# Shared-expert tiles stored in an array of their own and merged into the output by one accumulating transfer

**Trace summary.** One profiled execution on the slowest core, in us unless ns is written; L12 is line 12 of the kernel. 1 busy time (PEld: TensorE's weight loads), 2 busy tenths in 40 slices (PEclk: granted clock), 3 DMA queues, 4 the chain that ended last, 5 costly groups with the idle time before them and its releaser, 6 DMA issues.

```text
span 1532.6 us, 25397 instructions
## 1 busy us (share of the span) xinstructions
PE 1371.2 (89%) x8884; PEld 963.4 (63%) x8884; DVE 835.1 (54%) x1669; ACT 598.4 (39%) x1313; POOL 376.6 (25%) x332
## 2 busy tenths in 40 slices
PE   5789989998999998778329999999999999999997
PEld 3346555665656566345329676767777677676776
DVE  4337555564656567278722365455554555455462
ACT  2246556564656667142101333333232322323321
POOL 0110101001010100007775223323233232333331
PEclk9989999999999999898559999999999999999999
DMA  7443414141432400654141698898987989889752
GB/s 302 101 106 79 98 44 111 36 111 44 104 77 62 111 16 8 258 194 141 56 141 30 188 311 256 240 328 247 307 264 234 336 246 298 271 249 314 234 147 28
DMA packets 83432, 257.88 MB, mean 168 GB/s; under 512 B 14176, under 2 KB 14560, under 8 KB 73952
## 3 DMA queue, kind: packets, MB, share of 16 engines
q1 hardware_dynamic: 61840, 212.77, 42.2%
q0 software_dynamic: 21456, 43.35, 13.4%
HBM read 186.99 MB, written 33.98 MB: 144 GB/s over the span
## 4 chain that ended last, share of the span: by engine, by line
PE 28%; DMA 17%; DVE 7%; issue 4%; POOL 2%; ACT 1%; POOLq 0%; DVEq 0%; SPq 0%; ACTq 0%
DMA out<-arena,slot_tok 9%; PE psum L1186 8%; PE psum L1226 8%; PE psum L1191 8%; DMA xe<-h_dram,slot_tok 6%; PE psum L1106 2%; PE psum L1175 1%; POOL slot_dram L1061 1%; PE psum L1205 1%; POOL out L1087 1%; DMA out<-arena 1%; DVE arena L1514 1%; DVE x_mod L1382 1%; DVE arena L1363 1%; DVE arena L1386 1%
## 5 line engine op out<-in xcount | busy, mean ns | idle before, releaser
L1186 PE MATMUL psum<-wbuf,arena 128*128 128x352 f32 x1024 | 325.5, 461 | 0.0
L751 DVE TENSOR_REDUCE arena<-psum 128x1 f32<-128x128 f32 (+7 forms) x256 | 192.1, 753 | 151.0 <-PE psum L639 148.4
L1186 PEld LDWEIGHTS psum<-wbuf,arena 128*128 128x128 f32 x1024 | 189.7, 190 | 87.7 <-issue 0.9
L712 ACT ACTIVATE arena<-psum,arena 128x128 f32<-128x128 f32 (+7 forms) x256 | 190.0, 742 | 114.0 <-DVE arena L751 110.3
L1323 ACT ACTIVATE arena<-psum 128x352 f32<-128x352 f32 x96 | 44.6, 465 | 464.9 <-PE psum L1186 316.2
L1492 DVE TENSOR_TENSOR guT_lo<-psum,guT_hi 128x256 fp32r<-128x256 f32 x192 | 59.3, 351 | 293.9 <-ACT guT_hi L1315 293.9
L1087 POOL DMA_INDIRECT out<-arena,slot_tok x64 | 107.8, 1684 | 365.7 <-DMA out<-arena,slot_tok 234.6
L622 PE MATMUL psum<-hT,wg 128*128 128x512 f32 x384 | 186.6, 614 | 9.6 <-PEq L181 7.7
L649 PE MATMUL psum<-ident,arena 128*128 128x128 f32 x1152 | 174.5, 277 | 2.5 <-ACT arena L529 1.9
L637 PE MATMUL psum<-ks,qs 128*128 128x512 f32 (+3 forms) x384 | 152.4, 455 | 15.6 <-issue 6.7
L1061 POOL DMA_INDIRECT slot_dram<-entry,dest_u x96 | 98.8, 1029 | 199.8 <-DVEq L103 171.0
(11 more groups left out here) (156 smaller groups left out, 2182.6 us busy)
## 6 DMA issues: line engine op xcount, KB each, us to landing
wbuf<-wgu SPq DMA_DIRECT2D x64, 1408.0 KB, 7.4
wbuf<-wd SPq DMA_DIRECT2D x64, 512.0 KB, 8.3
qs<-arena SPq DMA_DIRECT2D x124, 128.0 KB, 2.4
ks<-arena SPq DMA_DIRECT2D x124, 128.0 KB, 2.3
wbuf<-wd SPq DMA_DIRECT2D x64, 192.0 KB, 10.8
arena<-wmod SPq DMA_DIRECT2D x6, 1024.0 KB, 12.9
xs<-x SPq DMA_DIRECT2D x2, 2048.0 KB, 14.4
oT_dram<-arena SPq DMA_DIRECT2D x8, 512.0 KB, 2.9
```

Of the source, the lines that this page charges most:

```text
L712: nc.scalar.activation(prob[:, n % 4, 0:w], s_bank(n)[:, 0:w], ACT.Exp, bias=low[:, i % 2, h:h + 1], scale=-1.0, accum_out=den[:, i % 2, h ...
L751: nc.vector.tensor_reduce(low[:, i % 2, h:h + 1], s_bank(n)[:, 0:(i + 1) * P], AX_X, ALU.min)\
L1186: last = nc.tensor.matmul(psum[:, 2 + up, 0:F], xeT[m % 2][:, k, :], gu_of(wbuf[e % WB])[:, k, cols], start=(k == 0), stop=(k == KD - 1))
```

**Starting point.**

| | before |
|---|---|
| median of 3 executions | 1537.49 us (1533.83 to 1539.16) |
| profiled execution | 1534.38 us, span 1532.6 us |
| TensorE matmul busy | 1371.2 us (89%) |
| VectorE busy | 835.1 us (54%) |
| ScalarE busy | 598.4 us (39%) |
| GpSimd busy | 376.6 us (25%) |
| DMA queue of GpSimd | 21456 packets, 43.35 MB |
| DMA queue of the hardware | 61840 packets, 212.77 MB |

**Task.**

```python
x = x + ga * attn(modulated_norm(x))          # the base of the output
h = modulated_norm(x)
d = einsum(silu(buf @ w_gate) * (buf @ w_up), w_down)     # 64 experts x 128 slots
y = sum over the 6 picked experts of topk_w * d[expert, slot]
y = y + (silu(h @ sh_gate.T) * (h @ sh_up.T)) @ sh_down.T # shared, every token
x = x + gb * y
```

**Modification.** Shared tiles are stored to a new array `shared_dram` in HBM, without waiting for an earlier add; a routed add waits only for the routed adds before it. VectorE, before it writes a `dsc` buffer again, waits for the counter of the kind of item that used it. When all adds and all stores have landed, one accumulating transfer over the whole array, 4 MB in rows of 8 KB, adds `shared_dram` to `out`.

```diff
+    shared_dram = nc.dram_tensor("shared_dram", [T, D], F32, kind="Internal").ap()
+    shared_rows = shared_dram.rearrange("(t p) d -> p t d", p=P)
...
+        def routed_before(m):
+            return m - shared_before(m)
...
+        kept = sem("kept")
+        merged = sem("merged")
...
                     wait_alone(pool, d_out, m + 1)
-                    if m:
-                        wait_alone(pool, added, m * 16)
+                    if item(m)[0] == "routed" and routed_before(m):
+                        wait_alone(pool, added, routed_before(m) * 16)
 
                     kind, t = item(m)
                     if kind == "shared":
-                        pool.dma_start(out_rows[:, t, :], dsc[m % AB], accum_op=ALU.add).then_inc(added, 16)
+                        pool.dma_start(shared_rows[:, t, :], dsc[m % AB]).then_inc(kept, 16)
                     else:
                       pool.indirect_dma_start(
...
-                pool.wait_ge(added, NI * 16)
+                wait_alone(pool, added, E * 16)
+                wait_alone(pool, kept, NT * 16)
+                pool.dma_start(out.rearrange("(r c) d -> r (c d)", c=4), shared_dram.rearrange("(r c) d -> r (c d)", c=4),
+                               accum_op=ALU.add, max_dma_last_dim=4 * D).then_inc(merged, 16)
+                pool.wait_ge(merged, 16)
...
                     if m >= AB:
-                        dve.wait_ge(added, (m - AB + 1) * 16)
+                        if item(m - AB)[0] == "shared":
+                            dve.wait_ge(kept, shared_before(m - AB + 1) * 16)
+                        else:
+                            dve.wait_ge(added, routed_before(m - AB + 1) * 16)
```

**Estimate beforehand.** The prediction took TensorE to set the pace in the last stage, with the merge wholly exposed behind it. Its sum was 1537.5 - 4 + 31 = 1564.5 us; it forecast 1564 us, range 1550 to 1580 us.

**Outcome.** New time over old: 1.0161, so slower.

| | before | after |
|---|---|---|
| median | 1537.03 us (1533.83 to 1539.16, 4 runs) | 1561.05 us (1557.72 to 1566.01, 4 runs) |
| ratio, with its 95% interval | | 1.0161 (1.0125 to 1.0197) |
| profiled execution | 1534.38 us, span 1532.6 us | 1563.32 us, span 1561.6 us |
| TensorE matmul busy | 1371.2 us | 1374.7 us |
| GpSimd busy | 376.6 us | 366.5 us |

The kernel became 24 us slower. The waits of the last stage come first (engine, what waited and for what, total us, times, longest us); they answer to the earlier trace rows. TensorE's line is of 860 to 1500 us, those of GpSimd are of the whole last stage.

The account below looks back on a forecast made before the run.

Parts of the forecast that it names:

- the prediction's main step: Behind the last tile: the new 4 MB merge runs with every engine idle, so all of it counts, 31 us.
- The way it named to a faster kernel: Earlier gathers remove nearly all 24.1 us of TensorE's waits, merge at 329 GB/s: ends at 1530 us; chance of faster 0.04.
- The size of the merge: Behind the last tile: 28 us estimated for moving 4 MB, and 3 us for issue and start.
- Its upper bound: Merge at the rate of a 256 KB shared add, 2.1 us or 125 GB/s: 33 us for 4 MB.
- The lower bound: Merge at the rate of plain 1024 KB stores landing in 5.7 us, 184 GB/s: 23 us.
- One reason given for doing better than the small adds: In the merge: rows of 8 KB should do better than the adds' 2 KB; no separate size given.
- The other part: In the merge: each value is still read, read again and added; no separate size, estimate 28 us in all.
- The gain of 4 us: Last stage and end: 3 us back as earlier gathers, and maybe 1 us from the last tile's shorter landing.
- earlier gathers: Last stage: two removed GpSimd waits, 6.6 and 6.4 us, lie off TensorE; 3 us of them come back.
- shared tiles seldom delay the chain: Last stage: at 14 of the 16 shared tiles GpSimd waited for VectorE's product, a wait that stays.
- The 1 us expected of the last landing: Kernel end: the last tile's landing, 3.9 us as an add, may be 1 us shorter as a plain store.

**Why the prediction was right in its direction and size, and where it missed.**

**The main cause.** The change adds a transfer of 4 MB behind everything else, and that is the slowdown. In the changed kernel's trace it is issued at 1534.0 us, lands 24.6 us later, and no engine computes meanwhile. The same transfer put alone behind the unchanged chain made the kernel slower by a ratio of 1.0169 (1.0146 to 1.0193), 26.0 us; the whole change had 1.0161 (1.0125 to 1.0197). That the merge is fully exposed and outweighs all the rest was the prediction's main step, and it held. The way it named to a faster kernel needed the merge in 16 us and nearly all of TensorE's waits for gathered rows gone; the merge took 24.6 us and the waits stayed. In numbers, 1564 us was forecast in a range of 1550 to 1580 us, 1561.05 us was measured.

**The size of the merge.** The prediction put it at 28 us plus 3 us for issue and start. It was 24.6 us from issue to landing, plus 1.4 us between the last store's landing and the issue: 26 us, so the term was 5 us too high. Its upper bound, 33 us at 125 GB/s, came from an add of 256 KB that kept the DMA engines busy for 2.1 us. By the same measure the merge kept them busy for 85.2% of 27.6 us, 23.5 us, which is 178 GB/s; why the small add moved its bytes more slowly was not isolated. With only half the array merged the landing fell from 24.6 to 13.9 us, which is 196 GB/s and 3.2 us fixed. The lower bound, 23 us from plain stores at 184 GB/s with their start in it, was the nearer one. One reason given for doing better than the small adds was wrong: the prediction expected rows of 8 KB to help, but the trace shows the accumulating transfer in 2048 data packets for 4.19 MB, 2 KB each like those of the last small add, while a plain copy of the same array went in 1024 packets of 4 KB and landed in 16.1 us. The other part, that reading the output and adding has a price, fits the 8.5 us between the two, but packet size and addition were not told apart. The Trainium skill, page "DMA: Bandwidth & Descriptors", section "Rules for kernel authors", says that an accumulating transfer reads its destination and writes it later; the slower landing of the add agrees with that, though no run here isolates the read.

**The gain of 4 us.** This step failed: 3 us were to come back as earlier gathers and 1 us at the last landing. The prediction read rightly that shared tiles seldom delay the chain: at 14 of 16 GpSimd waited for VectorE's product, and after the change it did so at 15 of 16. But none of the 3 us came back: TensorE's waits for gathered rows were 24.1 us before and 24.6 us after. Without the merge the changed kernel took 1539.46 us, a ratio of 1.0017 (1.0006 to 1.0028), so everything but the merge costs 2.6 us (0.9 to 4.3 us). The 1 us expected of the last landing isn't seen at the end either. The last store landed in 2.2 us against 3.8 us for the last add, but 5.6 us then passed until the span ended, against 2.9 us, so that from the last product to the end the kernel without the merge takes 9.0 us and the kernel before 8.0 us. The kernel that stores in turn, without a merge, has 5.7 us behind its last store too. Why was not found.

**Store and order pull in opposite directions.** With the shared tiles stored to their own array but still taking their turn in the chain, the kernel took 1532.17 us, a ratio of 0.9977 (0.9960 to 0.9993). Dropping the turns as well gave 1.0017. So storing instead of adding gains about 3.5 us, and dropping the waits, the part meant to free GpSimd, costs about 6 us (2 to 10 us between the ends of the two intervals). In the traces of those two kernels the difference is 4.5 us more waits for gathers (24.0 against 19.5 us) and 5.2 us more of lost TensorE clock (6.8 against 1.6 us), each read from one execution. With no shared write and no merge at all the kernel took 1526.47 us. One explanation is that an unordered store runs among gathers and adds in flight and delays them. It is not shown. All of GpSimd's waits for landings of adds and stores sum to 251.7 us with the freed chain and to 250.4 us with the kept one (237.5 us before routed adds behind routed adds, 12.9 us around shared stores). Gathers landed after a median of 7.2 us against 6.9 us, but two other kernels with the freed chain, with a copy and with half a merge at the end, have 6.9 and 6.8 us.

**How the clock comes in.** In the kernel without merge and with the freed chain, TensorE waited 3.21 us for a gather at 1029 us; the next eight matmuls took 4.88 us instead of 2.53 us, and the granted clock over the 40 us around is 0.91, where the kept chain has 1.00: part of the stretch ran at the lower level of 1.2 GHz instead of 2.4 GHz. The Trainium skill, page "TensorE: Matmul & The Clock Gate", section "Part 1: The HAM clock gate", says that the clock falls to half rate when the array has been idle. The trace agrees with the fall after a pause, but pauses of like length did not always bring one: after 3.23 us in the kernel without any shared write and 2.75 us in the one with the merge alone, the eight matmuls took their 2.53 us.

**What held the total together.** The merge was 5 us smaller than its term, and the rest of the change cost 2.6 us where 4 us of gain were expected, 6.6 us the other way. The two errors nearly cancel, and that the total came so close is in part luck. The parts don't add up exactly: 26.0 us of the merge alone and 2.6 us of the rest make 28.6 us, where the whole change measured 24.7 us by its ratio, 1.0161. The gap of 3.9 us lies within the interval of that ratio, 5.5 us to either side.

**What to carry to other kernels.**

Work put behind the last product is paid in full, so before moving adds into one transfer at the end, multiply its bytes by a rate taken from a large transfer of that kind (here 196 GB/s and 3.2 us fixed) and compare it with the time that the waits to be dropped really cost the bounding engine. No run here issued the merge, or a part of it, before the last product. A wait that hardly ever ends last is not a gain to be had; here dropping such waits was worse than keeping them. Change the kind of a transfer and its order one at a time: the store alone was a gain of 0.2%, the freed order a loss of 0.4%, both without a merge and so without the shared part in the output.

**What the runs showed of the hardware.**

- An accumulating transfer of 4 MB between two HBM arrays landed in 24.6 us in 2 KB packets, a plain copy of the same rows in 16.1 us in 4 KB packets, although both were written with rows of 8 KB. Half the add took 13.9 us. The 256 KB tiles show the same sizes: the last add went in 128 data packets of 2 KB, the last store in 64 of 4 KB.
- GpSimd's instruction for the 256 KB add took 0.86 to 1.03 us in the kernel before (median 0.97 us), for the store of the same tile 0.54 to 0.63 us in the changed one (median 0.60 us).
- The stage lengths of eight traces agree within 1.8 us once two terms are taken off, TensorE's waits for gathered rows (19.5 to 24.8 us) and its lost clock (0 to 6.8 us). Between the freed and the kept order of the stores, without a merge, 4.5 us of the difference lie in the first and 5.2 us in the second.
- The granted clock can stay at 1.00 through a wait of 3.23 us and fall after one of 2.31 us (eight matmuls then took 4.18 us), so the length of the last wait alone doesn't tell it. The first pair of rows is from the kernel without a shared write, the second from the one that copies in place of the merge:

```profile
1212.53 0.66 PE L1180 MATMUL psum<-ident,xe 128*128 128x128 f32 x4 [3.23 <-DMA xe<-h_dram,slot_tok]
1213.02 2.53 PE L1191 MATMUL psum<-wbuf,arena 128*128 128x352 f32 x8
```

```profile
901.70 0.74 PE L1186 MATMUL psum<-ident,xe 128*128 128x128 f32 x4 [2.31 <-DMA xe<-h_dram,slot_tok]
902.24 4.18 PE L1197 MATMUL psum<-wbuf,arena 128*128 128x352 f32 x8
```
